# Integer indices in the edge rows, one-hots on GpSimd, 128-column products and regrouped vector work in a four-layer graph network

### Which function is being tuned?

```python
ms = src_s[edge_src] + dst_s[edge_dst]
mv = src_v[edge_src] + dst_v[edge_dst]
w1, w2, w3, w4, w5 = jnp.split(w, [C0, 2 * C0, 2 * C0 + C1, 2 * C0 + 2 * C1], axis=1)
o0a = w1 * ms
o0b = w4 * (jnp.einsum('eud,ed->eu', mv, Y1) / SQ3)
...
ls, lv = _eq_lin(ds, dv, lin_ws, lin_bs, lin_wv)
alpha = ls[:, :H * A].reshape(e, H, A)
a = jnp.einsum('ehk,hk->eh', _smooth_leaky(alpha), alpha_dot)
amax = jax.lax.stop_gradient(jax.ops.segment_max(a, edge_dst, num_segments=n))
a = jnp.exp(a - amax[edge_dst])
a = a / (jax.ops.segment_sum(a, edge_dst, num_segments=n)[edge_dst] + 1e-12)
ns = jax.ops.segment_sum(vs * a[..., None], edge_dst, num_segments=n).reshape(n, H * H0)
```

### Which lines change?

The two row layouts hold the node indices as integer bits, so the indirect transfers read them from the row, and the copies into index tiles go. The one-hot of targets is made by GpSimd instead of VectorE, in all four layers. In the attention layers the vector weights of the dense and values products, and the broadcast maxima, are padded from 96 to 128 columns, and layer 0's scalar values product from 64 to 160 columns, adding into the same PSUM region. In layer 0 the half of the gate is folded into weights and its "+1" goes to ScalarE; the minimum of the exponent with 0 goes; the weighting is one operation instead of two. In layer 3 the logits use one operation less and the weighting two instead of four. The diff, cut:

```diff
-                ch.add(dve.tensor_copy(self.tail[:, :, 3], other.key[:]))
+                ch.add(dve.tensor_copy(self.tail[:, :, 3].bitcast(I32), other.key[:]))
...
# late_edges, GpSimd
-                pool.wait_ge(indexed, g + 1)
+                    pool.wait_ge(row_in[s], r * 16 + 16)
...
+                    for u in range(2):
+                        last = pool.tensor_scalar(hot[s % 2][:, u, 0, :], k.const("nodes"),
+                                                  rows[s][:, u, local_col:local_col + 1], None,
+                                                  ALU.is_equal)
+                    last.then_inc(compared, 1)
...
# late_edges, VectorE
-                    dve.tensor_copy(idx[s][:], rows[s][:, :, gather_col]).then_inc(indexed, 1)
...
-                    dve.tensor_tensor(hot[b][:, :, 0, :],
-                                      k.const("nodes").unsqueeze(1).to_broadcast([128, 2, PB]),
-                                      rows[s][:, :, local_col:local_col + 1].to_broadcast([128, 2, PB]),
-                                      ALU.is_equal).then_inc(compared, 1)
...
# attention_edges, GpSimd
-                pool.tensor_copy(idx[s][:], rows[s][:, :, R_SRC]).then_inc(indexed, 1)
-                pool.tensor_copy(idx_d[s][:], rows[s][:, :, R_DST]).then_inc(indexed, 1)
...
+            def one_hot(at):
+                g, s, r = at
+                pool.wait_ge(row_in[s], r * 16 + 16)
+                if past(g, DEEP):
+                    pool.wait_ge(summed, g - DEEP + 1)
+                pool.sem_inc(gate, 1)
+                for u in range(2):
+                    last = pool.tensor_scalar(hot[s][:, u, :], k.const("nodes"),
+                                              rows[s][:, u, R_LDST:R_LDST + 1], None, ALU.is_equal)
+                last.then_inc(hots, 1)
...
-                for stage, lag in ((index, 0), (gather, 0), (add_target, 1), (split, 3)):
+                for stage, lag in ((gather, 0), (one_hot, 0), (add_target, 1), (split, 3)):
...
# attention_edges, TensorE
                 for u in range(2):
-                    pe.matmul(p_d[:, u * DW:u * DW + n], ten_t[0][0:kk, u, 0, :], DL, start=True,
-                              stop=True, skip_group_check=True)
-                    lo = u * DW + n
                     for i in range(3):
-                        last = pe.matmul(p_d[:, lo:lo + FV], ten_t[0][:, u, 1 + i, :], dense_v[:, i, :],
-                                         start=i == 0, stop=i == 2, skip_group_check=True)
+                        pe.matmul(p_d[:, u * DW + 128:u * DW + 256], ten_t[0][:, u, 1 + i, :],
+                                  dense_v[:, i, :], start=i == 0, stop=i == 2, skip_group_check=True)
+                    last = pe.matmul(p_d[:, u * DW:u * DW + n], ten_t[0][0:kk, u, 0, :], DL, start=True,
+                                     stop=True, skip_group_check=True)
...
-                        pe.matmul(out[:, :, 0:sh], ten_t[1][0:96, u, 0, :], k.wt("l0_vlin_s"),
-                                  start=True, stop=True, skip_group_check=True)
+                        pe.matmul(out, ten_t[1][0:96, u, 0, :], vlin_s[:], start=True, stop=False,
+                                  skip_group_check=True)
                         for i in range(3):
-                            last = pe.matmul(out[:, :, sh:head_w], ten_t[1][:, u, 1 + i, :],
+                            last = pe.matmul(out[:, :, sh - vh:head_w], ten_t[1][:, u, 1 + i, :],
...
-                    last = pe.matmul(p_a[:, at:at + FV], hot_t[s][:, u, :],
+                    last = pe.matmul(p_a[:, at:at + 128], hot_t[s][:, u, :],
...
# attention_edges, ScalarE
+                    act.activation(gates[:], gates[:], ACT.Copy, bias=1.0).then_inc(squashed, 1)
...
# attention_edges, VectorE: layer 0, then layer 3, then the weighting
-                    dve.tensor_scalar(gates[:], gates[:], 0.5, 0.5, ALU.mult, ALU.add).then_inc(logited, 1)
...
-                    dve.tensor_scalar(al2[:], al[:], 0.4, 0.6, ALU.mult, ALU.add).then_inc(logited, 1)
-                    dve.wait_ge(logited, base + 1)
-                    dve.tensor_tensor(al2[:], d[:, :, 0:64], al2[:], ALU.mult).then_inc(logited, 1)
+                    dve.scalar_tensor_tensor(al2[:], al[:], 1.5, d[:, :, 0:64], ALU.add, ALU.mult)\
+                        .then_inc(logited, 1)
...
-                dve.wait_ge(argued, g * 2 + 1)
-                dve.tensor_scalar(arg[:], arg[:], 0.0, None, ALU.min).then_inc(argued, 1)
+                if not first:
+
+                    dve.wait_ge(argued, g * NA + 1)
+                    dve.tensor_scalar(arg[:], arg[:], 0.0, None, ALU.min).then_inc(argued, 1)
...
-                for u in range(2):
-                    e = ex[:, u, :, head_w:HW]
...
+                if first:
+                    every = ex[:].rearrange("p u h q -> p (u h) q")
+                    last = dve.tensor_tensor(
+                        every[:, :, 0:head_w], p_v[:, 0:320].rearrange("p (h q) -> p h q", q=head_w),
+                        every[:, :, head_w:HW].to_broadcast([128, 2 * heads, head_w]), ALU.mult)
```

More of the change, by code:

```diff
@@ L702, in late_edges @@
         rows = [k.sb(f"rows{s}", [128, 2, width]) for s in range(RING)]
-        idx = [k.sb(f"index{s}", [128, 2], I32) for s in range(RING)]
         msg = [k.sb(f"message{s}", [128, 2, FN]) for s in range(RING)]
@@ L716, in late_edges @@
         gathered = [k.sem(f"gathered{s}") for s in range(RING)]
-        (indexed, hots, turned, copied, hidden, silued, weighed, multiplied, summed, added, gate,
+        (cleared, hots, turned, copied, hidden, silued, weighed, multiplied, summed, added, gate,
          compared, tanhed, sp_gate) = (
-            k.sem(n) for n in ("indexed", "hots", "turned", "copied", "hidden", "silued", "weighed",
+            k.sem(n) for n in ("cleared", "hots", "turned", "copied", "hidden", "silued", "weighed",
                                "multiplied", "summed", "added", "gate", "compared", "tanhed",
@@ L730, in body @@
                     sp.wait_ge(turned, g - RING + 1)
+                    sp.sem_inc(sp_gate, 1)
+                    sp.wait_ge(gathered[s], r * 32)
                 sp.sem_inc(sp_gate, 1)
@@ L738, in body @@
             def body(j, c):
-                g, s, r = group(j, c, 0)
-                pool.wait_ge(indexed, g + 1)
-                if past(g, RING):
-                    pool.wait_ge(multiplied, (g - RING) * 5 + 5)
-                pool.sem_inc(gate, 1)
-                for u in range(2):
[L745 to L749, removed]
+                at = group(j, c, 0)
+                if at:
+                    g, s, r = at
+                    pool.wait_ge(row_in[s], r * 16 + 16)
+                    if past(g, RING):
+                        pool.wait_ge(multiplied, (g - RING) * 5 + 5)
+                    pool.sem_inc(gate, 1)
+                    for u in range(2):
+                        pool.indirect_dma_start(
+                            out=msg[s][:, u, :], out_offset=None, in_=k.table,
+                            in_offset=bass.IndirectOffsetOnAxis(
+                                ap=rows[s][:, u, gather_col:gather_col + 1].bitcast(I32), axis=0))\
+                            .then_inc(gathered[s], 16)
+                at = group(j, c, 1)
+                if at:
+                    g, s, r = at
+                    pool.wait_ge(row_in[s], r * 16 + 16)
+                    if past(g, 2):
+                        pool.wait_ge(summed, g - 1)
+                    pool.sem_inc(gate, 1)
+                    for u in range(2):
[3 more added lines that the diff above has]
+                    last.then_inc(compared, 1)
+            steps(pool, body, 1)
         @block.scalar
@@ L846, in _ @@
         def _(dve):
-            dve.memset(one[:], 1.0).then_inc(compared, 1)
-            dve.memset(acc[:], 0.0).then_inc(compared, 1)
-            dve.wait_ge(compared, 2)
+            dve.memset(acc[:], 0.0).then_inc(cleared, 1)
+            dve.wait_ge(cleared, 1)
             def body(j, c):
[L852 to L857, removed]
-                    dve.tensor_copy(idx[s][:], rows[s][:, :, gather_col]).then_inc(indexed, 1)
                 at = group(j, c, 1)
@@ L1228, in attention_edges @@
         S1 = 13
-        S2 = 15 if first else 4
+        S2 = 14 if first else 3
         NF = 4 if first else 3
+        NA = 1 if first else 2
+        SQ = 3 if first else 2
         DL = k.wt(f"{tag[0:2]}_as") if first else k.wt("l3_lin_s")
-        DW = 256 if first else 224
+        DW = 256
+        VLO = 32 if first else 0
         pair_bank = [p_w[:].rearrange("p u q -> p (u q)"), p_dst[:], p_t[:, 0, :], p_t[:, 1, :]]
@@ L1307, in gather @@
                         out=msg[s][:, u, :], out_offset=None, in_=k.table,
-                        in_offset=bass.IndirectOffsetOnAxis(ap=idx[s][:, u:u + 1], axis=0))\
+                        in_offset=bass.IndirectOffsetOnAxis(
```

(40 more changed lines are left out.)

101 lines of the change are left out of this document (44 added, 57 removed).

### What does the profiler show before the change?

One profiled execution on the slowest core, in us unless ns is written; L12 is line 12 of the kernel. 1 busy time (PEld: TensorE's weight loads), 2 busy tenths in 40 slices (PEclk: granted clock), 3 DMA queues, 4 the chain that ended last, 5 costly groups with the idle time before them and its releaser, 6 DMA issues. The chain is left out here.

```text
span 9835.2 us, 194154 instructions
## 1 busy us (share of the span) xinstructions
PE 7938.3 (81%) x41668; PEld 6769.0 (69%) x41668; DVE 6972.3 (71%) x28099; ACT 3491.1 (35%) x10365; POOL 5149.8 (52%) x6658
## 2 busy tenths in 40 slices
PE   0306888888888888999989997788788888888886
PEld 0205777777777776777767776677677777777775
DVE  4306888888888886666667775566788888888883
ACT  0002222222222222555556664688322222222222
POOL 6877777777764442444324442344555555555540
PEclk9998777777777776999989997555566666666665
DMA  5332222222221111222212221111222222222220
GB/s 197 78 60 45 45 45 45 45 45 45 45 37 32 31 31 19 53 54 54 49 42 57 57 57 28 46 48 47 47 42 41 41 41 41 41 42 41 41 36 9
DMA packets 684780, 468.51 MB, mean 48 GB/s; under 512 B 312707, under 2 KB 641592, under 8 KB 684003
## 3 DMA queue, kind: packets, MB, share of 16 engines
q0 software_dynamic: 256000, 249.17, 13.6%
q1 hardware_dynamic: 418178, 188.98, 7.7%
q10 hardware_dynamic: 10078, 25.68, 0.7%
HBM read 364.19 MB, written 97.24 MB: 47 GB/s over the span
## 5 line engine op out<-in xcount | busy, mean ns | idle before, releaser
L1316 POOL DMA_INDIRECT l_edges_message<-target_table,l_edges_index_dst x880 | 1411.3, 1604 | 268.7 <-issue 265.0
L745 POOL DMA_INDIRECT l_edges_message<-message_table,l_edges_index x880 | 835.1, 949 | 1164.2 <-DVE l_edges_index L858 1010.6
L822 PE MATMUL l_edges_sums<-l_edges_prod,l_edges_hot 128*125 128x192 f32 (+1 forms) x7040 | 1181.8, 321 | 16.6 <-DVE l_edges_prod L895 13.4
L1306 POOL DMA_INDIRECT l_edges_message<-message_table,l_edges_index x880 | 893.4, 1015 | 546.5 <-POOL l_edges_index_dst L1297 278.0
L1573 ACT ACTIVATE l_edges_logits_turned<-l_edges_head_logits 12x256 bf16<-12x256 f32 (+1 forms) x440 | 164.1, 373 | 2779.2 <-PE l_edges_head_logits L1424 2779.2
L822 PEld LDWEIGHTS l_edges_sums<-l_edges_prod,l_edges_hot 128*125 128x125 f32 x7040 | 1087.3, 188 | 40.3 <-issue 32.8
L1383 PE MATMUL l_edges_turned<-k_consts,l_edges_tensor_product 128*128 128x128 f32 x5280 | 904.9, 328 | 241.2 <-issue 169.4
L1412 PE MATMUL l_edges_dense<-l_edges_dense_v,l_edges_tensor_turned 128*128 128x96 f32 x5280 | 1068.4, 362 | 0.0
L1412 PEld LDWEIGHTS l_edges_dense<-l_edges_dense_v,l_edges_tensor_turned 128*128 128x128 f32 x5280 | 1042.9, 283 | 0.0
L782 ACT ACTIVATE l_edges_hot<-l_edges_hot,l_edges_rows 128x125 f32<-128x125 f32 x3080 | 938.7, 387 | 199.4 <-DVE l_edges_hot L873 198.6
L1383 PEld LDWEIGHTS l_edges_turned<-k_consts,l_edges_tensor_product 128*128 128x128 f32 x5280 | 785.1, 174 | 299.4 <-issue 295.6
(11 more groups left out here) (372 smaller groups left out, 18522.7 us busy)
## 6 DMA issues: line engine op xcount, KB each, us to landing
l_edges_rows<-rows_by_dst SPq DMA_DIRECT2D x660, 90.0 KB
l_edges_message<-message_table,l_edges_index POOLq DMA_INDIRECT x1760
rows_by_dst<-front_pad_d SPq DMA_DIRECT2D x20, 990.0 KB, 17.3
l_radial_rows<-rows_by_dst SPq DMA_DIRECT2D x220, 90.0 KB
place_row_buffer<-in_edge_rows_dram SPq DMA_DIRECT2D x50, 328.1 KB
rows_by_src<-front_pad_s ACTq DMA_DIRECT2D x20, 759.0 KB, 12.6
l_edges_rows<-rows_by_src SPq DMA_DIRECT2D x220, 69.0 KB
l_edges_message<-target_table,l_edges_index_dst POOLq DMA_INDIRECT x880, 3.4
```

What stands on the lines that cost most here:

```text
L745: pool.indirect_dma_start(out=msg[s][:, u, :], out_offset=None, in_=k.table, in_offset=bass.IndirectOffsetOnAxis(ap=idx[s][:, u:u + 1], ax ...
L822: last = pe.matmul(out[0:PB, bank, col:col + n], hot[b][:, u, y, :], m, start=u == 0, stop=u == 1, skip_group_check=True)
L1306: pool.indirect_dma_start(out=msg[s][:, u, :], out_offset=None, in_=k.table, in_offset=bass.IndirectOffsetOnAxis(ap=idx[s][:, u:u + 1], ax ...
L1316: pool.indirect_dma_start(out=msg[s][:, u, :], out_offset=None, in_=k.table_dst, in_offset=bass.IndirectOffsetOnAxis(ap=idx_d[s][:, u:u + ...
```

### How long did it take before?

| | |
|---|---|
| three runs | 9,832.48 us median, 9,814.05 to 9,838.8 |
| the profiled execution | 9,837.26 us, its span 9,835.2 us |
| TensorE busy | 7,938.3 us (81%) |
| VectorE busy | 6,972.3 us (71%) |
| GpSimd busy | 5,149.8 us (52%) |
| ScalarE busy | 3,491.1 us (35%) |
| mean granted TensorE clock | 0.777 of 2.4 GHz |
| edges of layer 0 / 1 / 2 / 3 in the span | about 700 to 3,700 / 4,000 to 4,950 / 5,000 to 6,100 / 6,980 to 9,600 us |

### What happened to the run time?

The kernel now needs 1.5% less time.

The changed kernel takes 9,681.44 us (9,676.98 to 9,684.45), against 9,830.26 us for the kernel before: the ratio is 0.985, 95% interval 0.9833 to 0.9867. It is faster by about 149 us, less than a third of what was forecast, and outside the range. The profiled span is 9,675.1 us, its mean granted clock 0.838 (0.777 before).

A forecast was written before the change was run, and what follows sets the result against it. In the attention layers TensorE was taken to bound slow groups and VectorE fast ones. From 9,832 us, 260 us less in layer 0, 220 in layer 3 and nothing in layers 1 and 2 gave 9,350 us, range 9,080 to 9,620.

The forecast's parts named there:

- GpSimd, 73% busy in layer 0, takes two comparisons a group: Layer 0: GpSimd, 73% busy, takes on two comparisons a group, which limits the layer to about 12.4 us a group.
- the forecast of 1.2 us less: Layer 0: each group was expected to take 1.2 us less, 260 us in all.
- layer 3 takes 1.0 us a group less: Layer 3: each group was expected to take 1.0 us less, 220 us in all.
- VectorE loses 1.0 us of work a group in layer 0 and 0.9 in layer 3: Attention layers: VectorE work removed, 1.0 us a group in layer 0, 0.9 in layer 3; 420 us if all on the path.
- widening 96 columns to 128 is nearly free: TensorE, attention layers: products of 96 columns widened to 128 should cost nearly nothing.
- more columns streamed lift the clock: TensorE: more columns and fewer waits lift the granted clock, paying for up to 0.37 us twice a group in values products.
- layers 1 and 2 gain nothing: Layers 1 and 2: no gain expected, because TensorE is nearly always busy there.
- The strongest way to the other side: Layer 0: clock stays, GpSimd's comparisons wait on VectorE, over 1 us each, GpSimd sets the time; 9,950 us; slower 0.07.

### Why was the prediction wrong?

The direction was right, the size was not: 9,350 us was forecast, with 9,080 to 9,620 as the range, and 9,681 us was measured. The main cause is one part of the change that works against the rest: the one-hot of targets that the attention layers make on GpSimd. With that alone put back on VectorE the kernel took 9,476 us, 206 us less, 3.6% under the kernel before and inside the range. The account of the parts, each from a run on the chip:

| kernel | time (us) | against before |
|---|---|---|
| before | 9,830 | |
| before, wide products alone | 9,701 | -129 |
| less work on VectorE and integer indices alone (attention's one-hot on VectorE, narrow products) | 9,689 | -141 |
| both | 9,476 | -354 |
| both, and attention's one-hot on GpSimd (the change) | 9,681 | -149 |

The second part holds all that the change does in layers 1 and 2; no run had the integer indices alone. Taken one by one the two parts gain 270 us, together 354. Most of the difference arises in layer 0 while GpSimd also places rows for layer 1: there one part alone gains 0.13 us a group, the other 0.20, and both 0.83, in 150 groups. The one-hot on GpSimd takes 206 us back: by the times a group, 0.91 us in each of these 150 groups and 0.33 us in each of the 220 of layer 3.

Point by point:

- **That GpSimd, 73% busy in layer 0, takes two comparisons a group and so limits layer 0 to about 12.4 us a group: this is the step that failed.** It took the busy time for the load: 73% of 13.6 us are 9.9 us, so 12.4 us left 2.5 us for two comparisons. They took 1.25 us, and still the 150 groups in which rows are placed took 13.70 us each, as against 13.62 before. What was left out are GpSimd's gaps, above all the 0.3 us ahead of nearly every indirect transfer. In the kernel before, GpSimd was busy 739 us in 1,000 of this stretch, but of the other 261 us it waited only 17 us for VectorE's logits, 0.2 us a group; so about 13.4 of 13.6 us were taken already. The integer indices freed some 1.0 us of that: two casts went, and the gap ahead of the first gather fell from 0.91 to 0.30 us. The comparisons took it back and the slack with it: in the changed kernel 11.1 us busy and 2.6 us of gaps fill a group, and in 1,000 us the logits are never waited for. With the one-hot on VectorE, and all else as in the change, a group took 12.79 us, 0.39 us of it a wait for the logits (30.6 us in 1,000). So about 12.4 us, the forecast's figure, is GpSimd's limit without the comparisons and not with them. In the 70 groups after that stretch the forecast of 1.2 us less nearly held: 1.07 was measured.

- **That layer 3 takes 1.0 us a group less: 0.25 was measured, and a second effect of the same move explains 0.45 us of the rest.** There GpSimd is busy 64% of the time, so load is not the reason; the order is. The one-hot has to wait until TensorE has read the buffer six groups back, and it stood ahead of the transfers that fetch the target's row. These came late, and VectorE waited for them, 27.5 us in 1,000. With nothing changed but the order, the transfers first, layer 3 went from 11.61 to 11.16 us a group and the kernel from 9,681 to 9,596 us. The forecast put GpSimd's part in layer 3 at nothing and did not ask what stands behind its comparisons in its order. In this order layer 3 is even 0.12 us a group faster than with the one-hot on VectorE (11.28). The one-hot on VectorE in layer 0, and on GpSimd behind the transfers in layer 3, was not tried.

- **That VectorE loses 1.0 us of work a group in layer 0 and 0.9 in layer 3, 420 us if it were all on the path: the term itself was too large.** It agrees with the lengths of the removed records added up, and consecutive records of VectorE overlap: in layer 3 a record of 0.29 us is followed by the next 0.21 us after its start. VectorE's busy time fell from 11.2 to 10.6 us a group in layer 0 and from 9.6 to 9.1 in layer 3, about 240 us in all by an estimate from 412.00 and 388.30 us busy in 500, and from 405.46 and 392.95. What VectorE does is mostly on the path, in layer 3 at least: with the cut operations of its logits and weighting put back there, VectorE was busy 0.34 us a group longer, and the group took 0.28 us longer. Less work on VectorE, with the integer indices, gained 141 us with narrow products and 225 us with wide ones; 105 us of the 225 fall to the 150 groups where rows are placed, in which the integer indices also unload GpSimd, so that is not VectorE's gain alone.

- **That widening 96 columns to 128 is nearly free and that more columns streamed lift the clock: right, and it did more than pay for the wider values product.** Six records of 128 columns took 0.83 us at 2.4 GHz, where 96 columns had taken 0.86. The mean granted clock went from 0.79 to 0.88 in layer 0 and from 0.67 to 0.79 in layer 3 with the width alone, and went back to 0.78 and 0.65 when the width alone was taken out of the change, with a time of 9,834 us, no gain at all. The Trainium skill, "TensorE: Matmul & The Clock Gate", in the section "What's actually happening", says that throttled is TensorE's default state and that activity releases it, in two levels of 1.2 and 2.4 GHz. On the two levels the traces agree, with the same six records at 1.49 us in one group and 0.83 in another; why more columns raise the granted clock is not shown. The values product widened from 64 to 160 columns does cost something, as forecast: 0.44 us at the high clock, against 0.33 for the 64-column product of a fast group before.

- **That layers 1 and 2 gain nothing: nearly right.** They took 18 us less of 2,068. In the window from 4,000 to 4,500 us TensorE is busy all the time before and after. With the same two comparisons GpSimd went from 218 to 365 us of 500 there, and the two layers did not get slower.

- **The strongest way to the other side,** that GpSimd's comparisons make layer 0 GpSimd's, named the right danger. It did happen, in 150 of 220 groups, but it was tied to an unchanged clock and comparisons of over 1 us, and slower had a chance of 0.07. The comparisons took 0.63 us each, the clock did rise, and the gains in the other stretches hid the loss in the total.

The Trainium skill, "GPSIMD Engine Reference", in the section "Engine selection", advises VectorE for elementwise work and calls one-input operations on GpSimd roughly line-rate. Here the two one-input comparisons cost 1.25 us a group on GpSimd, and one two-input comparison of the same 250 columns 0.42 us on VectorE, three times less; the measurement decides, and the advice stands even for one input.

### What carries over to other kernels?

Before work moves to an engine that issues transfers, add its gaps to its busy time, and ask how much of the rest it truly waits for others: 73% busy was about 98% taken here. A gap that has the same length in every round is no wait for the engine that the profile happens to name. In an engine's in-order list, an operation that waits for a buffer belongs behind the transfers that another engine needs next; moving one line was worth 85 us. Price a removed operation by the time from its start to the next start, not by its record's length, where records overlap. Where TensorE's granted clock is low and products of 64 or 96 columns take as long as one of 128, padding them to 128 is worth a try.

### What did the runs show of the hardware?

- Columns that add nothing to the result can make a kernel faster: 96 columns padded to 128 (and 64 to 160) lifted the mean granted clock of the span from 0.777 to 0.836 and took 1.3% off the time.
- A comparison of 128x125 on GpSimd takes 0.59 us at the least, and 1.6 us at the most in the changed kernel (median 0.635), so two of them cost three times what VectorE's single 128x250 comparison does (0.42 us).
- Ahead of an indirect transfer GpSimd stood idle for 0.3 us in most cases. Where a cast had just written the indices it was 0.91 us; with the indices read from the row it was 0.30 us at the same place.
- In the same 1,000 us of layer 0 the record of the cast of 128x8 logits on GpSimd went from a mean of 636 to 900 ns with an unchanged instruction; with the one-hot back on VectorE it was 572 ns. Its length says little: in the changed kernel the record starts 0.55 to 0.61 us before that of the transfer ahead of it ends, in all 73 rounds, and in the kernel before a cast that had to wait for its input took 0.19 us.
